# Bias rows folded into an open PSUM group, routing kept in PSUM, low parts moved to GpSimd, and new instruction orders in a fused four-layer kernel

**Profiler page.** The page is one execution under the profiler, slowest core; times in us unless marked ns, Lnnn a source line. Parts: engine busy times, 40 slices in busy tenths (PEclk is TensorE's granted clock), DMA queues, the critical chain, the costliest instruction groups (busy, mean ns, idle before and its releaser), DMA issues.

```text
span 75.4 us, 2042 instructions; the slowest of 8 cores (74.2 to 75.4 us)
## 1 busy us (share of the span) xinstructions
PE 64.7 (86%) x685; PEld 51.1 (68%) x685; DVE 53.0 (70%) x225; ACT 45.8 (61%) x142; POOL 37.1 (49%) x55
## 2 busy tenths in 40 slices
PE   0009999899999999999999999999999929999970
PEld 0008469474255786466895589899999829999960
DVE  4299558641696978939879877837898999633960
ACT  0611904527599798999983108897966926849000
POOL 7110403209845999029109935637599991324100
PEclk9999999999999999999999999999999999999999
DMA  0998999999999994000000000000000000010001
GB/s 14 245 148 220 267 332 346 296 361 324 353 299 319 350 356 176 0 0 0 0 9 4 0 0 0 0 9 0 0 0 9 0 0 0 4 43 0 0 0 35
DMA packets 3057, 8.52 MB, mean 113 GB/s; under 512 B 472, under 2 KB 1440, under 8 KB 2792
## 3 DMA queue, kind: packets, MB, share of 16 engines
q1 hardware_dynamic: 2820, 8.07, 34.7%
q10 hardware_dynamic: 228, 0.33, 1.7%
HBM read 8.27 MB, written 0.13 MB: 111 GB/s over the span
## 4 chain that ended last, share of the span: by engine, by line
PE 73%; DVE 11%; DMA 6%; issue 4%; POOL 2%; ACTq 1%; DVEq 0%
PE bank L696 11%; DMA sml_sb<-in_smls 6%; PE bank L812 5%; PE bank L813 5%; PE bank L843 5%; PE bank L845 5%; PE bank L844 5%; PE bank L814 5%; PE bank L712 4%; PE bank L689 3%; PE bank L775 3%; PE bank L782 3%; PE bank L839 2%; DVE pT_low L1200 2%; POOL rstd L328 2%
## 5 line engine op out<-in xcount | busy, mean ns | idle before, releaser
L503 ACT ACTIVATE hide<-bank,vec_sb 128x128 f32<-128x128 f32 x64 | 17.6, 382 | 6.2 <-PE bank L814 4.1
L328 POOL TENSOR_TENSOR rstd<-mv,neghalf 128x1 f32<-128x1 f32 x8 | 4.8, 598 | 18.0 <-DVE mv L1148 18.0
L344 POOL TENSOR_TENSOR hide_low<-hide 128x512 bf16<-128x512 f32 x8 | 8.7, 1100 | 8.0 <-ACT hide L503 8.0
L843 PE MATMUL bank<-w_sb,hide 128*128 128x128 bf16 x64 | 11.7, 219 | 0.0
L845 PE MATMUL bank<-w_sb,hide_low 128*128 128x128 bf16 x64 | 11.6, 219 | 0.0
L844 PE MATMUL bank<-w_low,hide 128*128 128x128 bf16 x64 | 11.6, 217 | 0.0
L813 PE MATMUL bank<-hT,w_low 128*128 128x128 bf16 x64 | 11.6, 220 | 0.0
L812 PE MATMUL bank<-hT,w_sb 128*128 128x128 bf16 x64 | 11.6, 220 | 0.0
L814 PE MATMUL bank<-hT_low,w_sb 128*128 128x128 bf16 x64 | 11.5, 217 | 0.0
L463 ACT ACTIVATE probs<-negs,negmax 128x128 f32<-128x128 f32 x32 | 10.2, 392 | 1.2 <-DVE negmax L1191 1.1
L696 PE MATMUL bank<-k_bd,q_g 128*128 128x512 f32 x16 | 10.2, 737 | 0.3 <-DVE k_bd L1177 0.2
(11 more groups left out here) (206 smaller groups left out, 159.4 us busy)
## 6 DMA issues: line engine op xcount, KB each, us to landing
w_sb<-in_experts SPq DMA_DIRECT2D x8, 512.0 KB, 16.9
bias_sb<-in_bias SPq DMA_DIRECT2D x2, 1024.0 KB, 11.3
mat_sb<-in_mats SPq DMA_DIRECT2D x1, 516.0 KB, 16.0
mat_sb<-in_mats SPq DMA_DIRECT2D x1, 256.0 KB, 5.4
sml_sb<-in_smls SPq DMA_DIRECT2D x1, 254.2 KB
mat_sb<-in_mats ACTq DMA_DIRECT2D x1, 240.0 KB, 3.1
mat_sb<-in_mats SPq DMA_DIRECT2D x1, 192.0 KB, 5.6
mat_sb<-in_mats SPq DMA_DIRECT2D x1, 160.0 KB, 6.2
```

Of the source, the lines that this page charges most:

```text
L344: pool.tensor_tensor(hide_low[:, slot, :], hide[:, slot, :], high(hide[:, slot, :]), ALU.subtract).then_inc(s_hl_pool, 1)
L503: ins = act.activation(hide[:, slot, col], up_bank(n)[:, col], ACT.Relu, bias=vec("exp_b1", e * FC + c, 1))
L843: pe.matmul(down_bank(n), high(hide[:, slot, tok]), high(w2), start=False, stop=False)
```

**Old kernel.**

| what | value |
|---|---|
| time, median of 3 runs | 77.79 us (77.14 to 77.88) |
| profiled execution, its own time | 77.19 us |
| its span on the slowest core | 75.4 us (cores 74.2 to 75.4) |
| TensorE busy | 64.7 us (86%), 685 matmuls |
| VectorE busy | 53.0 us (70%), 225 instructions |
| ScalarE busy | 45.8 us (61%), 142 |
| GpSimd busy | 37.1 us (49%), 55 |
| from 20 to 40 us: TensorE, VectorE, ScalarE, GpSimd | 19.71, 15.71, 18.41, 10.96 us |
| from 60 to 65 us: TensorE, VectorE | 3.43, 4.79 us |
| chain of waits, share by engine | PE 73%, DVE 11%, DMA 6%, issue 4%, POOL 2% |

**Task.**

```python
# x: (16, 128, 128)
# layer 0: pairs of features rotated by theta and phi
# layer 1: adapter
hidden = gelu(x @ down_W.T + down_b)
hidden = where(valid, hidden @ expert_W[idx].T + expert_b[idx], hidden) + domain_emb[idx]
x = _layernorm(hidden @ up_W.T + up_b + x) * ln_gamma + ln_beta
# layer 2: transformer block, 16 heads of 8
emb = silu(sin_emb(timestep)) @ W_ada + b_ada
scale, shift = split(emb)
x = _ln(x) * (1.0 + scale) + shift
q, k, v = x @ Wq + bq, x @ Wk + bk, x @ Wv + bv          # split into heads
probs = softmax(where(src_mask, -inf, q @ k.T / sqrt(8) + attention_bias))
x = x + ((probs @ v) @ Wo + bo)
h = _ln(x) * g2 + beta2
x = x + (gelu2(h @ W1 + b1) @ W2 + b2)                    # gelu2(z) = z * sigmoid(1.702 z), W1: 128x512
# layer 3: style from a hypernetwork on the subject, then experts
h = (x - mean) * rsqrt(var + 1e-5) * ln_g + ln_b
h_norm = (h - h.mean(1)) * rsqrt(h.var(1) + 1e-8)         # statistics over the sequence
h = h_norm * (softplus(gamma(subject)) + 1e-8) + beta(subject)
gates, idx = top_k(softmax(h @ router_w), 2)
gates = gates / gates.sum(-1)                             # combine: gates scattered to (N, 8)
hid = relu(einsum('nd,edf->nef', h, exp_w1) + exp_b1)     # 8 experts, 128 -> 512
eout = einsum('nef,efd->ned', hid, exp_w2) + exp_b2       # 512 -> 128
return x + einsum('ned,ne->nd', eout, combine)
```

**Change tried.**

- `output_start` is gone. The group of PSUM that `attended` ends is accumulated into further by `ff_down`, with group checks skipped; `turn_ff` writes with start=False so that it leaves the neighbouring data's state alone.
- bo and b2 become rows 9 and 8 of the three-part bf16 bias table (`bias_p`, now 74 partitions) and are added by one bf16 matmul each; bv is added when the context is copied (`context_turned`). `PAIR` and `rows_sb` are gone.
- The routing's `lead` and `rank` lie in PSUM, and `lead` reads one of its operands there.
- The nine angle operations of the time embedding go from VectorE to GpSimd, as twelve. GpSimd makes the low part of every hidden unit but the last; `weights2_low` is done before the hidden units.
- The orders on all engines are new. ScalarE has one more table load.

```diff
-PARTS = 72
+ROWS = E + 2
+PARTS = 64 + ROWS
...
-        lead, tied, ahead = [sb(n, [128, NB, E, E]) for n in ("lead", "tied", "ahead")]
-        rank, rexp = [sb(n, [128, NB, E]) for n in ("rank", "rexp")]
+        tied, ahead = [sb(n, [128, NB, E, E]) for n in ("tied", "ahead")]
+        rexp = sb("rexp", [128, NB, E])
...
+        def rank(b):
+            return P[5 + b][:, 408:408 + E]
+
+        def lead(b):
+            return P[5 + b][:, 0:E * E].rearrange("p (e f) -> p e f", e=E)
...
-        LOW_ON_DVE = (1, 3, 5, 7, 9, 11, 13, 15)
+        LOW_ON_DVE = (15,)
...
+            def time_angle(n):
+
+                if n > 1:
+                    pool.wait_ge(p_t, n - 1)
+                if n == 1:
+                    pool.wait_ge(p_idf, 1)
+                    ins = pool.tensor_scalar(steps_t[:, :], idf[:, NB:2 * NB], 0.01, 4000.0, ALU.mult, ALU.mult)
+                elif n == 2:
+                    ins = pool.tensor_scalar(angle_t[:, :], steps_t[:, :], vec("freq"), None, ALU.mult)
+                elif n == 3:
+                    ins = pool.tensor_scalar(turns_t[:, :], angle_t[:, :], 1.0 / TWO_PI, vec("half_turns", 0, 1), ALU.mult, ALU.add)
+                elif n == 4:
+                    ins = pool.tensor_scalar(whole_t[:, :], turns_t[:, :], ROUND, ROUND, ALU.add, ALU.subtract)
+                elif n == 5:
+                    pool.tensor_scalar(turned0_t[:, :], whole_t[:, :], -C1, None, ALU.mult).then_inc(p_tt, 1)
+                    pool.tensor_scalar(turned1_t[:, :], whole_t[:, :], -C2, None, ALU.mult).then_inc(p_tt, 1)
+                    ins = pool.tensor_scalar(turned2_t[:, :], whole_t[:, :], -C3, None, ALU.mult)
+                elif n == 6:
+                    pool.wait_ge(p_tt, 1)
+                    ins = pool.tensor_tensor(left0_t[:, :], turned0_t[:, :], angle_t[:, :], ALU.add)
+                elif n == 7:
+                    pool.wait_ge(p_tt, 2)
+                    ins = pool.tensor_tensor(left1_t[:, :], turned1_t[:, :], left0_t[:, :], ALU.add)
+                elif n == 8:
+                    ins = pool.tensor_tensor(left2_t[:, :], turned2_t[:, :], left1_t[:, :], ALU.add)
+                elif n == 9:
+                    ins = pool.tensor_scalar(left3_t[:, :], left2_t[:, :], vec("half", 0, 1), PI_LO, ALU.add, ALU.min)
+                else:
+                    ins = pool.tensor_scalar(angles_t[:, :], left3_t[:, :], -PI_LO, None, ALU.max)
+                ins.then_inc(p_t, 1)
...
-                pool.tensor_copy(bias_f[:, 128:], sml("b2_rep", PARTS)).then_inc(p_parts, 1)
+                pool.tensor_copy(bias_f[:, 128:], sml("rows_rep", PARTS)).then_inc(p_parts, 1)
...
+            time_angle(1)
+            time_angle(2)
+            time_angle(3)
             constants()
+            time_angle(4)
+            time_angle(5)
             identity()
             masked()
+            time_angle(6)
+            time_angle(7)
+            time_angle(8)
+            time_angle(9)
+            time_angle(10)
             inverse_root(0, 0)
             inverse_root(1, 0)
             inverse_root(0, 1)
+            inverse_root(1, 1)
+            weights2_low(0)
+            weights1_low(0)
             biases()
-            inverse_root(1, 1)
-            weights1_low(0)
+            weights2_low(1)
             weights1_low(1)
-            weights2_low(0)
             weights1_low(2)
+            weights2_low(2)
+            weights2_low(3)
             weights1_low(3)
             weights1_low(4)
+            weights2_low(4)
+            weights1_low(5)
             inverse_root(2, 0)
-            weights1_low(5)
-            weights2_low(1)
-            inverse_root(3, 0)
             weights1_low(6)
-            weights2_low(2)
-            inverse_root(4, 0)
-            weights1_low(7)
-            inverse_root(2, 1)
-            hidden_low(0)
-            weights2_low(3)
-            hidden_low(2)
-            inverse_root(3, 1)
-            weights2_low(4)
-            inverse_root(4, 1)
-            hidden_low(4)
-            hidden_low(6)
             weights2_low(5)
             weights2_low(6)
             weights2_low(7)
+            weights1_low(7)
+            inverse_root(3, 0)
+            inverse_root(4, 0)
+            inverse_root(2, 1)
+            hidden_low(0)
+            hidden_low(1)
+            hidden_low(2)
+            inverse_root(3, 1)
+            hidden_low(3)
+            hidden_low(4)
+            inverse_root(4, 1)
+            hidden_low(5)
+            hidden_low(6)
+            hidden_low(7)
             hidden_low(8)
+            hidden_low(9)
             hidden_low(10)
+            hidden_low(11)
             hidden_low(12)
+            hidden_low(13)
             hidden_low(14)
...
-                act.activation(rows_sb[:, :], PAIR, ACT.Copy).then_inc(p_style, 1)
...
-                act.activation(ctxT[:, b, :], CTX_TURNED, ACT.Copy).then_inc(s_ctxT, 1)
+                act.activation(ctxT[:, b, :], CTX_TURNED, ACT.Identity, bias=vec("bv")).then_inc(s_ctxT, 1)
...
             tables("silu_and_others")
             sines()
-            time_sines()
             subject_out()
-            time_silu()
             tables("gelu_and_others")
             adapter_hidden(0)
+            adapter_hidden(1)
+            tables("silu_and_others")
+            time_sines()
+            time_silu()
             style_first_out()
-            adapter_hidden(1)
             tables("natural_log_exp_and_others")
+            style_second_out()
+            style_third_out()
             queries(0, 0)
+            style_values()
             queries(0, 1)
-            style_second_out()
+            style_exp()
             queries(0, 2)
             queries(0, 3)
+            style_log()
             values(0)
             exps(0)
-            style_third_out()
             exps(1)
             turned_high(0)
+            queries(1, 0)
             exps(2)
-            style_values()
             turned_high(1)
             exps(3)
             turned_high(2)
-            queries(1, 0)
+            queries(1, 1)
             turned_high(3)
-            style_exp()
-            queries(1, 1)
             queries(1, 2)
-            queries(1, 3)
-            values(1)
+            tables("exp_and_others")
             exps(4)
             context_turned(0)
-            style_log()
+            queries(1, 3)
             exps(5)
-            tables("exp_and_others")
+            exps(6)
+            ff_in(0)
             turned_high(4)
-            ff_in(0)
-            exps(6)
+            values(1)
...
-                pe.matmul(PAIR, vec("bv0"), mat("Wo"), start=True, stop=False)
-                pe.matmul(PAIR, mat_sb[0:2, MAT["ident"][0]:MAT["ident"][0] + 2], sml("row_pair", 2), start=False, stop=True)
...
             def attended_start(b):
 
-                pe.wait_ge(p_style, 3)
+                pe.wait_ge(p_pick, 1)
+                pe.wait_ge(p_bias, 2)
                 pe.matmul(main(b), x2T[:, b, :], ident, start=True, stop=False)
-                pe.matmul(main(b), sml("ones", 1), rows_sb[0:1, :], start=False, stop=False)
+                pe.matmul(main(b), pick[:, E + 1:E + 2].to_broadcast([PARTS, S]), bias_p[:, 128:], start=False, stop=False)
...
-                pe.transpose(side(b), nrm3[:, b, :], ident).then_inc(s_tf, 1)
+                pe.matmul(side(b), nrm3[:, b, :], ident, start=False, stop=True, is_transpose=True, skip_group_check=True
+                          ).then_inc(s_tf, 1)
...
-            def output_start(b):
-
-                pe.matmul(main(b), x2T[:, b, :], ident, start=True, stop=False)
-                pe.matmul(main(b), ctxT[:, b, :], mat("Wo"), start=False, stop=False)
-                pe.matmul(main(b), sml("ones", 2), rows_sb[:, :], start=False, stop=False)
...
             def ff_down(b, part):
+                if part == 0:
+                    pe.matmul(main(b), pick[:, E:E + 1].to_broadcast([PARTS, S]), bias_p[:, 128:], start=False, stop=False, skip_group_check=True)
                 pe.wait_ge(s_ff, b * 2 + part + 1)
                 for c in range(part * (FC // 2), (part + 1) * (FC // 2)):
-                    ins = pe.matmul(main(b), ff[:, b, c, :], mat("W2", c * 128, 128), start=False, stop=(c == FC - 1))
+                    ins = pe.matmul(main(b), ff[:, b, c, :], mat("W2", c * 128, 128), start=False, stop=(c == FC - 1), skip_group_check=True)
...
-            subject()
             adapter_chosen()
             adapter_bias()
-            adapter_turn(0)
+            subject()
             adapter_down(0)
             adapter_up()
+            adapter_turn(0)
             adapter_down(1)
             adapter_out(0)
+            adapter_turn(1)
+            masks(0)
+            adapter_out(1)
+            style_first()
             embedding_products()
-            style_first()
-            adapter_turn(1)
             style_second()
-            adapter_out(1)
             turn_normed(0)
```

(246 more changed lines are left out.)

24 lines of the change are left out of this document (removed).

**Outcome.** The edit cost 1.9% of the run time.

The kernel after took 79.12 us (median of 4 runs, 78.69 to 79.66), beside 77.79 us of the kernel before. The ratio is 1.019, with a 95% interval from 1.0137 to 1.0244: the change made the kernel slower, by 1.9% or about 1.5 us (1.33 us between the medians). The interval leaves open whether it is over 2%. The cores' spans were 74.2 to 75.4 us before and are 75.0 to 77.1 us after. All ratios here are taken from fast runs alone (in some executions every kernel takes some per cent longer), while the medians are of all runs.

What follows compares the result with a forecast made beforehand. The prediction took TensorE to bound the kernel nearly from end to end; gains of 1.1 + 0.9 + 1.2 + 0.4 = 3.6 us, less some 0.5 for new waits, gave 74.7 us, between 72.9 and 76.8.

Steps and rivals of the forecast that it cites:

- its term for the start: At the kernel's start, VectorE's shorter list and the adapter's matmuls ahead of the subject's should give some 0.4 us.
- half of the first sample's matmuls: Ahead of the router: of 1.8 us of TensorE work removed for the first sample, half counted, 0.9 us, as ScalarE is full.
- VectorE's shorter list: At the start: fewer VectorE operations, counted with the adapter's matmuls ahead of the subject's as some 0.4 us gained.
- 2.2 + 0.6 - 1.1: TensorE work removed: about 2.2 us of output_start and bias rows, 0.6 of PAIR products, less the second sample's 1.1.
- a way to lose: Low parts on GpSimd stretch VectorE's own work; named within the strongest way to end slower, which gives 78.8 us.
- the second sample's matmuls: TensorE work removed in the second sample's part, about 1.1 us, should come off in full.
- the hole: Expert stage: TensorE's 1.57 us idle at 60.2 us, until VectorE's low part of unit 5; about 1.2 us expected back.
- The strongest way to the other side: Extra table load and GpSimd's queue each delay a chain over 1.5 us, VectorE stretched: 78.8 us; slower by over 1%: 0.06.
- GpSimd's queue: On GpSimd an inverse root stands behind six low parts, which could hold up a chain by over 1.5 us.
- 0.5 for new waits: Taken off the summed gains: some 0.5 us for new waits of in-order engines.

**Why the prediction was wrong.**

The prediction was 74.7 us, faster, for a change that took 79.12 us against 77.79. The step that failed first is its term for the start: a gain of 0.4 us, with nothing put down for the loads, where the first scores came 3.74 us later (mean of the cores). The second is half of the first sample's matmuls, 0.9 us, of which hardly anything came.

**The main cause, which the prediction did not see.** The two new bias rows made the bias table 74 rows high instead of 72, and the table of small matrices has the same height. Its late load, 187.9 KB, then took 6.47 us of packets (mean of the cores) instead of 3.03 us for 254.2 KB, with 3 updates of its semaphore in the trace instead of 13. `style_first`, the style's first matmul, needs it and stands, in TensorE's fixed order, ahead of the time embedding's products and of attention. Padding the table to 80 rows in the kernel after, and nothing else, brought the ratio to the kernel before from 1.019 to 0.9952 (79.12 us to 77.57), or some 1.9 us: without the 74 rows the change is no longer slower. Padding it from 72 to 74 rows in the kernel before took that from 77.97 us, measured beside it, to 83.90 us. With 80 rows the kernel before stayed as it was (ratio 0.9995). Of the two loads of the table only the late one counts in the kernel after: with the early one alone at 74 rows it took 77.58 us. The rule that the Trainium skill gives in "DMA: Bandwidth & Descriptors" (section "Why a DMA increments its semaphore by 16 and not by 1") names the mechanism: the largest divisor up to 16 of the row count is the number of DMA engines, 12 for 72 rows, 2 for 74, 16 for 80. The semaphore's 13, 3 and 16 updates agree.

**The start: 0.4 us to be gained, 3.74 us lost.** The load is not all of it. The profiles differ by up to 0.4 us in when the vectors land, so the parts are best counted from VectorE's first operation on them to the first scores: 13.08 us before, 16.69 after, 15.08 with 80 rows, 14.20 with 80 rows and GpSimd's memsets first again, 13.00 with all the old orders back. So 1.6 us of the start are the row count, 0.9 the memsets, 1.1 the rest.

The memsets: the prediction counted VectorE's shorter list as a gain, but the nine angle operations that went to GpSimd were put ahead of its memsets, and the first of them waits for VectorE. So the memset of q_g ran at 4.9 to 6.2 us, by core, instead of 0.84 us, and three small VectorE operations that overlap each other took 1.09 to 1.28 us instead of 0.14 to 0.23. With the memsets first again (and 80 rows) the kernel took 75.99 us, ratio 0.982 against 0.9952, or about 1.0 us. The Trainium skill, "SBUF — State Buffer", section "SBUF: two separate sides", says that GpSimd and VectorE share a pair of ports, which a GpSimd operation, or a VectorE operation of some kinds, takes for its whole length while the other waits. A VectorE operation of 0.23 us that took 1.28 us beside the memsets agrees with such a wait; the two engines' operations began within 0.01 us of each other, so the rows do not tell which had the ports first.

The rest, 1.1 us, comes with the new orders, with a table load of 1.28 us more on ScalarE and style products ahead of the first scores; with all the old orders back it is gone (first scores at 17.06 us, 16.97 before). Which of these it is was not separated.

**The first sample's matmuls: 0.9 us to be gained, hardly anything came.** The prediction took half of 1.8 us, as ScalarE is full there too. (By its own terms, 2.2 + 0.6 - 1.1, it is 1.7 us, which changes nothing.) In the best case, with the old orders, the stretch from the first scores to the router shrank from 26.21 to 26.02 us, by 0.2 us; in the kernel after it grew by 0.33, although the style products, 1.15 us, had left it. With the old orders TensorE waited 1.09 to 1.11 us for VectorE's gated values ahead of the first sample's second feed-forward matmuls, on every core, where `output_start` had filled 0.95 us and no wait was seen. The rows point to VectorE and GpSimd, not to ScalarE: just ahead of the gated values a VectorE operation on 128x2 values, `style_g`, took 1.08 us beside GpSimd's low parts of the weights, which had moved there, and 0.22 us before, with GpSimd idle. In the kernel after `style_g` took 1.08 us as well, and the one ahead of it 0.67 instead of 0.17; behind them TensorE waited 0.7 us for VectorE's `pT_low`, where `output_start` had stood. Two more new waits there are 0.6 us for the context's copy and 0.5 for `ctxv`. That low parts on GpSimd stretch VectorE's work the prediction had named as a way to lose, but left out of this term. No run took this stretching away by itself, so its share is read from the rows and not tested.

**The expert stage: 2.3 us forecast, 3.02 us measured.** The forecast was 1.1 us of the second sample's matmuls and 1.2 of the hole, a wait of TensorE for VectorE's low part. Of the 1.1 us, the 0.41 us bias row of `attended_start` lies ahead of the router, so some 1.9 us were forecast for the stage itself. The mechanism was right and its size too low. From the router to the last matmul it is 29.39 us before and 26.37 us in every variant with this stage. In the timeline before, the hole made a step of 1.79 us between two matmuls whose usual step is 0.06, and `output_start` took 0.96 us; after, both are gone, and the rest is small steps. `tied`, a step of the routing, fell from 0.96 to 0.22 us beside GpSimd's subtractions, with one operand in PSUM, and GpSimd's fifteen low parts of 1.04 us each kept up with TensorE. The routing in PSUM, the weights' low parts made earlier and the hidden units' low parts on GpSimd were changed together; what each did for the hole was not separated.

**The strongest way to the other side** was put down as the table load and GpSimd's queue, with 78.8 us. That 79.12 us lies near is luck. The queue's long waits did not come: with eleven low parts ahead of the first inverse root behind them (the prediction counted six) GpSimd was idle for 2.59 us before that root on the slowest core, and with that queue the expert stage is 26.37 us. VectorE's own work was stretched by GpSimd, as it said: by memsets at the start, and by the weights' low parts ahead of the router.

**Taken together.** With the table at 80 rows and the old orders ahead of the experts the same changes to the arithmetic took 74.73 us beside 77.22, ratio 0.9642, a gain of 2.8 us. The forecast was a gain of 3.1 us, so it is near that kernel, not the one that was timed. Even there the sum is near by luck in part: by stages the means give 3.02 us for the experts, 0.2 for the stretch ahead of them and nothing for the start, where the terms were 2.3, 0.9 and 0.4, less 0.5 for new waits. In the kernel that was timed, a row count and the new orders at the start took back more than all of it.

**What to carry to other kernels.**

When a diff changes the shape of a tile, look at every load of this shape before any compute is counted: two rows of zeros alone, 74 instead of 72, cost 6 us here, and 80 rows cost nothing. An in-order engine turns the latest of its loads into a wait for all that stands behind it, so ask what the first user of each load now stands ahead of. A matmul taken out on the chain brings its length only if what the next one waits for is ready by then: here 0.95 us of matmuls went and a wait of 1.09 us came. An operation moved to another engine takes its waits along: here they pushed harmless memsets into a stretch where VectorE was needed. And ask what small VectorE operations lie beside GpSimd's new long ones.

**What the runs showed of the hardware that I had not expected.**

- A load of 74 rows of 2,600 bytes took 6.47 us of packets and one of 80 rows as wide 2.49 us. With rows of 3,616 bytes, 72 rows took 3.03 us, 74 rows 8.55 us and 80 rows 2.64 us. Of these loads' packets at most 4 were under way at once with 74 rows, and at most 9 to 16, by core, with 72 or 80.
- A row of three GpSimd memsets, 0.95, 0.23 and 0.31 us, held three VectorE operations on a few elements until 0.02 us behind its end: they took 1.09 to 1.28 us each, and 0.14 to 0.23 us with the memsets moved away.
- Beside GpSimd's subtractions of 128x512 values (1.04 us each) a VectorE operation on 128x2 values took 1.08 us, and 0.22 us with GpSimd idle.
- From the router on, TensorE's stage took 26.37 us in the mean in all five kernels that had it as changed, with mean starts of the router from 43.08 to 47.25 us, and 26.36 to 26.38 us on every single core: what happened ahead of the stage did not change its length.
